# First attention's scores: one plain f32 product in place of three products of split parts

## The diff under test

The scores are one product of `xT0` with plain f32 folded keys. The f32r tiles, VectorE's stages that filled them, and their two semaphores go; ScalarE now drains the folded keys and x by itself, and its drain frees the PSUM region. The order of the other work stays.

```diff
-        fold_k = sb("fold_k", [P, G, HEADS, KL], f32r)
+        fold_k = sb("fold_k", [P, G, HEADS, KL])
...
-        x_hi, x_lo = (sb(n, [P, G, QL], f32r) for n in ("x_hi", "x_lo"))
...
-        fold_k_lo = sb("fold_k_lo", [P, G, HEADS, KL], f32r)
...
                 def input_T(g):
-
-                    act.wait_ge(x_split, turn * G + g + 1)
                     drain(("xnT", g, 0), xT0[:, g, :], lambda ps: ps[:, 0:QL])
...
                 def keys0(half):
-                    b = burst("fold_k", 0, half)
-                    act.wait_ge(written[b.region], b.is_written())
-                    act.activation(fold_k[:, :, 8 * half:8 * half + 8, :],
-                                   psum[b.region][:, :].rearrange("p (h g k) -> p g h k", g=G, k=KL), ACT.Copy).then_inc(fold_k_ready, 1)
+                    drain(("fold_k", 0, half), fold_k[:, :, 8 * half:8 * half + 8, :],
+                          lambda ps: ps[:, :].rearrange("p (h g k) -> p g h k", g=G, k=KL))
...
-                def keys0_lo(half):
-
-                    dve.wait_ge(fold_k_ready, turn * 2 + half + 1)
-                    ps, free, _ = opened(("fold_k", 0, half))
-                    dst = slice(8 * half, 8 * half + 8)
-                    for g in SEQS:
-                        last = dve.tensor_tensor(out=fold_k_lo[:, g, dst, :],
-                                                 in0=ps[:, :].rearrange("p (h g k) -> p g h k", g=G, k=KL)[:, g, :, :],
-                                                 in1=fold_k[:, g, dst, :].bitcast(f32), op=ALU.subtract)
-                    last.then_inc(free, 1)
-
-                def input_T(g):
-
-                    ps, free, _ = opened(("xnT", g, 0))
-                    link(dve.tensor_copy(x_hi[:, g, :], ps[:, 0:QL]))
-                    dve.tensor_tensor(out=x_lo[:, g, :], in0=ps[:, 0:QL], in1=x_hi[:, g, :].bitcast(f32),
-                                      op=ALU.subtract).then_inc(x_split, 1)
...
                         for c in range(0, HEADS, 8):
                             rows_of = slice(t * P, (t + 1) * P)
-                            last = three_products(ps[:, c * KL:(c + 8) * KL],
-                                                  (x_hi[:, g, rows_of], x_lo[:, g, rows_of]),
-                                                  (fold_k[:, g, c:c + 8, :], fold_k_lo[:, g, c:c + 8, :]))
+                            last = mm(ps[:, c * KL:(c + 8) * KL], xT0[:, g, rows_of], fold_k[:, g, c:c + 8, :], start=True, stop=True)
                         last.then_inc(full, 1)
```

More of the change, by code:

```diff
@@ L360, in build @@
         ms_ready, rs_ready = sem("ms_ready"), sem("rs_ready")
-        x_split, x_taken = sem("x_split"), sem("x_taken")
-        fold_k_ready = sem("fold_k_ready")
+        x_taken = sem("x_taken")
         y_ready = {l: sem("y_ready" + l) for l in "13"}
@@ L1018, in stages @@
                          "ctx3": context3, "mask": mask, "squares": mean_squares, "ctx1": context1,
-                         **of_each("xnT", input_T), "fold_k_0": lambda: keys0_lo(0), "fold_k_1": lambda: keys0_lo(1), **drain_T("a3T", xT["3"]),
+                         **drain_T("a3T", xT["3"]),
                          **of_each("y1T", lambda g: low_y("1", g)), **of_each("y3T", lambda g: low_y("3", g)),
```

## The program it belongs to

```python
x = _L0_xattn_ref(x, ctx_1024, ...)
...
normed = hidden_states * rsqrt(mean(hidden_states**2) + EPS) * norm_w
q = split_heads(normed @ wq)          # 16 heads of 64
k = split_heads(key_value_states @ wk)
v = split_heads(key_value_states @ wv)
attn = softmax(einsum('bhqd,bhkd->bhqk', q, k))
...
return hidden_states + ctx @ wo
```

## Baseline

| | before |
|---|---|
| median of 3 runs | 615.67 us |
| the profiled execution: time, span | 618.8 us, 617.0 us |
| TensorE (PE) busy | 554.2 us, 90% |
| VectorE (DVE) busy | 441.6 us, 72% |
| ScalarE (ACT) busy | 376.6 us, 61% |
| GpSimd (POOL) busy | 147.2 us, 24% |
| loop, 297 to 366 us: PE, DVE, ACT busy | 65.29, 53.32, 46.85 of 69 us |
| first turn, 20 to 55 us: PE, DVE, ACT busy; granted clock | 29.70, 24.85, 16.07 of 35 us; 0.84 |
| VectorE: low part of folded keys (x32) | 20.6 us |
| VectorE: both parts of x (x32) | 13.5 us |

### Its profile

One profiled execution on the slowest core, in us unless ns is written; L12 is line 12 of the kernel. 1 busy time (PEld: TensorE's weight loads), 2 busy tenths in 40 slices (PEclk: granted clock), 3 DMA queues, 4 the chain that ended last, 5 costly groups with the idle time before them and its releaser, 6 DMA issues.

```text
span 617.0 us, 12915 instructions
## 1 busy us (share of the span) xinstructions
PE 554.2 (90%) x5020; PEld 434.3 (70%) x5020; DVE 441.6 (72%) x1041; ACT 376.6 (61%) x720; POOL 147.2 (24%) x162
## 2 busy tenths in 40 slices
PE   2888989999999899989999899989999999988875
PEld 2757666868867687767867687868876787767544
DVE  4276579857795869857895869866995779766443
ACT  1443357547774787368774778367764878367543
POOL 5013020303122321314031421314031421313004
PEclk9788999999999999999999999999999999999999
DMA  7300000010000100001000100001000100000001
GB/s 229 67 1 27 1 2 1 1 28 3 0 2 1 45 1 2 2 1 45 1 0 2 45 1 1 1 2 45 1 2 2 44 1 2 1 18 2 1 1 35
DMA packets 18347, 10.21 MB, mean 17 GB/s; under 512 B 3440, under 2 KB 17648, under 8 KB 18288
## 3 DMA queue, kind: packets, MB, share of 16 engines
q1 hardware_dynamic: 18288, 9.39, 5.5%
HBM read 7.28 MB, written 2.10 MB: 15 GB/s over the span
## 4 chain that ended last, share of the span: by engine, by line
PE 60%; ACT 18%; DVE 15%; issue 4%; POOL 3%; DVEq 0%; POOLq 0%
PE ps_big L1244 13%; ACT probT L618 6%; PE ps_big L1322 5%; PE ps_small L1276 5%; PE ps_big L1276 5%; DVE nmax L829 5%; ACT pre L645 4%; PE ps_big L1228 3%; PE ps_big L1307 3%; PE ps_big L1211 3%; PE ps_big L1267 3%; PE ps_small L1384 2%; PE ps_small L1376 2%; PE ps_big L1376 2%; PE ps_big L1384 2%
## 5 line engine op out<-in xcount | busy, mean ns | idle before, releaser
L829 DVE TENSOR_REDUCE nmax<-ps_big 128x16 f32<-128x1024 f32 x96 | 114.2, 1218 | 47.1 <-PE ps_big L1307 37.6
L618 ACT ACTIVATE probT<-ps_big 128x1024 f32<-128x1024 f32 x64 | 62.8, 1021 | 52.8 <-PE ps_big L1326 52.8
L510 POOL TENSOR_TENSOR early<-early,rsum 128x1024 f32<-128x1024 f32 x16 | 44.0, 2752 | 186.5 <-DVE rsum L865 186.5
L573 ACT ACTIVATE probT<-ps_big 128x1024 f32<-128x1024 f32 x32 | 30.9, 1013 | 43.4 <-PE ps_big L1267 43.4
L518 POOL TENSOR_TENSOR rstd<-var,half_power 128x4 f32<-128x4 f32 (+1 forms) x24 | 23.7, 987 | 135.5 <-DVE var L889 135.5
L629 ACT ACTIVATE hT<-ps_big,cols 128x256 f32<-128x256 f32 x128 | 50.0, 475 | 7.9 <-PE ps_big L1244 7.6
L645 ACT ACTIVATE pre<-pre,shift,rstd 128x128 f32<-128x128 f32 x92 | 37.9, 485 | 12.2 <-POOL shift L519 12.2
L603 ACT ACTIVATE early<-early,rs 128x1024 f32<-128x1024 f32 x32 | 36.4, 1147 | 8.5 <-DVE early L844 8.3
L1244 PE MATMUL ps_big<-y_hi,up_hi 128*128 128x256 f32 x128 | 38.8, 303 | 1.5 <-DVE y_lo L925 1.5
L844 DVE TENSOR_TENSOR early<-ps_big,nmax 128x1024 f32<-128x1024 f32 x32 | 39.2, 1225 | 1.1
L1322 PE MATMUL ps_big<-qT,k_blocks 32*128 32x256 f32 x512 | 35.8, 394 | 3.8 <-ACT probT L618 3.4
(11 more groups left out here) (268 smaller groups left out, 1359.3 us busy)
## 6 DMA issues: line engine op xcount, KB each, us to landing
x_in<-x SPq DMA_DIRECT2D x8, 256.0 KB, 3.6
out<-pre SPq DMA_DIRECT2D x7, 256.0 KB, 3.0
early<-L_xattn_wk SPq DMA_DIRECT2D x1, 512.0 KB, 3.6
early<-L_xattn_wq SPq DMA_DIRECT2D x1, 512.0 KB, 4.4
early<-L_xattn_wv SPq DMA_DIRECT2D x1, 512.0 KB, 6.5
early<-L_xattn_wo SPq DMA_DIRECT2D x1, 512.0 KB, 7.9
c_in<-ctx SPq DMA_DIRECT2D x8, 64.0 KB, 2.7
m_in<-mask_Bx1x1xS_if SPq DMA_DIRECT2D x8, 64.0 KB, 3.4
```

The costliest lines, as they stand in the source:

```text
L510: pool.tensor_tensor(out=prob[:, g, 1, :].rearrange("p (h k) -> p h k", k=KL), in0=prob[:, g, 1, :].rearrange("p (h k) -> p h k", k=KL), i ...
L618: act.activation(probT[l][:, g, 4 * half:4 * half + 4, :], psum[b.region][:, :].rearrange("p (c q) -> p c q", q=QL), ACT.Exp, scale=scale) ...
L829: return dve.tensor_reduce(out=nmax[l][:, g, part * HEADS:(part + 1) * HEADS], in_=ps[:, :].rearrange("p (h k) -> p h k", k=KL), op=ALU.ma ...
```

## A guess before measuring

TensorE was taken as the bound, working 64.5 of every 68 us in the loop. Loop turns adding 8.0 us and the first turn about 2 made 10, taken as 8: 623.8 us, range 619.5 to 628 us.

## Measured

The kernel now needs 0.6% more time.

The kernel after takes 620.95 us (median of 11 runs, 617.43 to 623.86), the kernel before 617.13 us beside it (11 runs, 614.54 to 618.73; the three runs that were known ahead of the prediction are among them). The ratio is 1.006, 95% interval 1.0038 to 1.0081: slower, by less than 1%. The profiled execution of after took 621.83 us.

The account below looks back on a forecast made before the run.

Parts of the forecast that it names:

- A third of the products does not mean a third of the time: Scores on TensorE: four plain f32 products of a sequence take 3.65 us against 2.77 us for twelve split ones.
- The price of the plain product: Scores on TensorE: 0.91 us per plain product of 512 columns, so two sequences cost 1.76 us more each turn.
- TensorE's wait for VectorE's low part of the folded keys: Ahead of the scores: the weight load's wait, 4.3 us in seven loop turns, 0.61 us each, goes.
- Seven loop turns: In the loop: 1.76 less 0.61 is 1.15 us more for each of seven turns, 8.0 us.
- The first turn, ahead of the loop: Scores start at a lower clock, so plain products cost more, and VectorE waits for the tiles: about 2 us.
- VectorE's 34 us: Work saved on VectorE mostly buys nothing; strongest opposing case: it shortens TensorE's waits over 1.2 us a turn, about 614 us.
- The 2 us that the prediction took off its sum: Later waits: an emptier VectorE should shorten a few by tenths of a microsecond, so 8 was taken instead of 10 us.

## Review

### Why the prediction was right about the side and about twice too high in size

**The main cause.** The kernel is slower because one plain f32 product of 512 columns takes 0.86 us on TensorE, and the three f32r products that it replaces take 0.69 us (0.231 us each). TensorE is the bound, at 65 of 69 us in the loop. With the plain product alone, and VectorE's splitting kept, the kernel took 625.75 us, ratio 1.0133: 1.30 us more in each loop turn, of which 0.65 and 0.66 us stand in the two stretches of scores. Taking VectorE's work away gives half of that back, and leaves 69.30 us a turn against 68.65 us. These 0.65 us, in six of the seven loop turns, make 3.9 us; the medians went from 617.13 to 620.95 us. The ratio of 1.006 (1.0038 to 1.0081) lies within 1%, where the prediction gave 0.26, and not over it, where it gave 0.70; its likeliest time was 623.8 us, 8 us over the 615.67 us known then, and its range of 619.5 to 628 us holds the result near its lower end.

**"A third of the products does not mean a third of the time": right.** That was the step that set the side. The Trainium skill, page "FP8 and Floating Point Precision", section "TensorE Precision Notes", puts a true FP32 product at four passes through the array. The trace is near that: two records of 0.43 us each, in all 3.7 times the 0.231 us of an f32r product of the same width.

**The price of the plain product: the first term that was mis-sized.** It was worked out by doubling 0.456 us, which a plain f32 product of 256 columns takes in `output0`, the first block's probabilities times its folded values. At 0.91 us a product and 2.77 us for all split stretches, the term was 1.76 us a turn; it measured 1.31 us. Width isn't the reason: with the scores made in products of 256 columns they took 0.43 us each and the kernel 621.62 us, no more than with 512. The products of `output0` sum eight different weight tiles in one PSUM region, those of the scores each write columns of their own; which of these differences costs the 0.03 us wasn't tried. Also, the split scores of the first sequence took 3.05 us behind their wait, not 2.77 us; but a plain product in that place took 3.70 us, so the difference stayed 0.65 us.

**TensorE's wait for VectorE's low part of the folded keys, 0.61 us a turn, goes: right in size, by a condition that the prediction didn't name.** The row that it read has the wait of the weight load; TensorE's products themselves waited 0.37 us, and the rest shows as a longer stretch of scores behind the wait (3.70 us with the wait, 3.44 us without, both of plain products). With VectorE's splitting taken away and three f32r products kept (of the high parts only), the kernel took 616.88 us, ratio 1.0006 (0.9983 to 1.0029), and the turn stayed at 68.66 us. The wait of TensorE on the low parts (2.6 us in seven turns) had turned into one on y_bias (3.1 us in seven turns), an instruction of ScalarE that frees the PSUM region that the next products on TensorE write. With y_bias moved to VectorE as well, the same kernel took 611.59 us and 67.71 us a turn; with y_bias moved and the low parts kept it took 618.21 us and 68.64 us a turn. So there were two limits. In the kernel before, y_bias ended at 300.49 us; with the 0.14 us by which the products followed it in the kernel without VectorE's low parts, the next products could have begun at 300.63 us, and they began at 300.69 us. The limits lay some 0.06 us apart, and dropping one freed nothing. With the plain product the wait came back in full (turns of 69.95 us with VectorE's splitting and 69.30 us without, 0.65 us), but only because the longer plain product had itself moved past the second limit: for the first sequence the dearer scores were hidden in the room that opened, for the second they were paid. The sum of the prediction treats the two terms as independent; they aren't. A reader who took the 0.61 us as the worth of that wait in the kernel before would have been wrong by all of it.

**Seven loop turns: one too many.** The sum took its change for each of the seven. In the first loop turn the dearer products cost nothing, as the way there ran through VectorE's maxima and ScalarE: from VectorE's first maximum of that turn to its last group of them it took 42.46 us before and 42.50 us after.

**The first turn, ahead of the loop: taken as 2 us, measured 1.1 us.** At the transposes of the first probabilities TensorE stands at 48.94 us in place of 47.81 us, and the 1.1 us holds through the rest of that turn.

**VectorE's 34 us: right that they buy nothing, wrong to give 2 us for them.** With instructions of the same sizes put back on VectorE where nobody waits for them the kernel took 621.51 us, against 620.95 us without. The 2 us that the prediction took off its sum for a few shorter waits brought it nearer to the result by luck: the sum was too high by the price of the product, by one loop turn and by the first turn.

### What to carry to other kernels

Price a product from a group with the same operands, target and way of summing, or give the estimate the spread that groups of one shape show (0.43 and 0.456 us here). Before a wait is booked as a gain, ask what the next instruction on that engine waits for and when that would have come: if it ends right beside the old limit, as here 0.06 us from it, the wait only changes its name, and only both together pay. And two terms that act on the same stretch, one that lengthens it and one that starts it earlier, are to be laid on one timeline against the next limit, not added.

### What the runs showed of the hardware

A plain f32 product of 512 columns holds TensorE for 0.86 us at the full granted clock, an f32r one for 0.231 us. Three f32r products of split parts take 0.69 us, so splitting was the faster way on TensorE; in this kernel it stayed the faster one although VectorE's splitting stood on the path, by 0.65 us a turn. The same kind of plain product took 0.43 us at 256 columns, half of 0.86 us to within 0.01 us, while `output0` with the same shape took 0.456 us.

The Trainium skill, page "TensorE: Matmul & The Clock Gate", section "Back-to-back issue gap", gives N / 2.4 + 2.5 ns for an isolated product at full clock, by which 512 columns would take 216 ns, and about 131 ns a product for a sustained stream. The products here stand in a stream, and a quarter of the plain one is 215 ns, while the f32r ones start 231 ns apart. So the trace agrees with the first figure and not with the second, and the measurement decides.

Runs of one kernel spread with the granted clock: the kernel before took 612.65 us in a run at 0.999 and 619.81 us in one at 0.978. Windows of 2 us in the first turn (length, busy us of PE, PEld, DVE, ACT, POOL with their instructions, granted clock, DMA share, GB/s), before and then after:

```profile
76.00:78.00 2.00, 2.00 (x24) 0.96 (x20) 1.37 (x7) 0.45 (x1) 0.00 (x0) 0.50 0.00 0
```

```profile
76.00:78.00 2.00, 2.00 (x35) 1.47 (x38) 1.25 (x6) 0.25 (x1) 0.00 (x0) 1.00 0.00 0
```

In the profiled execution of before TensorE, busy without a break, was held at the lower level, 1.2 GHz, where after had 2.4 GHz. The first value products took 3.48 us there, from 75.55 to 79.03 us, and 1.86 us after, from 76.61 to 78.47 us. That 1.6 us is in one profile and not in the other, and not the change's. The two spans, 617.0 and 620.0 us, differ by 3.0 us; a comparison of these two profiles by their ends alone would have missed by the 1.6 us.
